# Four middle edge groups per layer leave the gather ring: three of their four blocks are fetched row by row from SyncE's queue

### What does this kernel compute?

```python
def _sage_conv(x, src, dst, W_l, b_l, W_r):
    msgs = x[src]
    agg = jax.ops.segment_sum(msgs, dst, num_segments=N_NODES)
    deg = jax.ops.segment_sum(jnp.ones((src.shape[0],), x.dtype), dst, num_segments=N_NODES)
    mean = agg / jnp.maximum(deg, 1.0)[:, None]
    return mean @ W_l + b_l + x @ W_r
...
h = jax.nn.relu(_sage_conv(x, src, dst, W1_l, b1, W1_r))
h = jax.nn.relu(_sage_conv(h, src, dst, W2_l, b2, W2_r))
return h @ W3 + b3
...
x = _layernorm(x + _L0_gnn_ref(x, edge_index, ...), axis=-1)
```

### What was edited?

Four middle groups per layer leave the ring, which has 300 groups then. In each of four stages one of them is multiplied into the dense bank `psD` at the stage's start, from a buffer `lone` of its own, and added to `acc` after eight ring groups, before the dense steps use the bank. Three of its four blocks are fetched by SyncE: the edge indices lie in one row of `tables`, SyncE loads them into registers and issues one DMA per row, 384 per lone group, sixteen between two dense steps of the stage before. The fourth block is one indirect DMA of GpSimd.

```diff
-TAIL_GROUPS = NGG - 4 - STAGE * (HW + 1) - STEPS + 8
+LONE = HW - 1
+G1 = G0 + (NGG - LONE) // 2
+BY_ROW = GB - 1
+LONE_POS = 200
+TAIL_GROUPS = NGG - LONE - 4 - STAGE * (HW + 1) - 8
...
+    d[:, D_POS + G1:D_POS + G1 + LONE] = LONE_POS
...
+        lone = sb("lone", [P, GB, RW])
+        lone_oh = sb("lone_oh", [P, GB, WN])
...
-        tables = sb("tables", [65, NGG * 4], I32)
+        tables = sb("tables", [98, NGG * 4], I32)
...
+        edge_rows = [tables[96 + k // 2:97 + k // 2, k % 2 * GB * P:(k % 2 + 1) * GB * P] for k in range(LONE)]
...
+            for k in range(LONE):
+                e = (G1 + k) * GB * P
+                sp.dma_start(edge_rows[k], src[e:e + GB * P].rearrange("(o e) -> o e", o=1)).then_inc(s_lone_idx, 16)
...
+            regs = [sp.alloc_register(f"sp_edge{k}") for k in range(32)]
+            def lone_rows(rows_dram, l, k, j0, j1):
+                if j0 == 0 and l * LONE + k:
+                    sp.wait_ge(s_lone_mm, l * LONE + k)
+                for j in range(j0, j1, len(regs)):
+                    n = min(len(regs), j1 - j)
+                    sp.load(regs[0:n], edge_rows[k][:, j:j + n])
+                    for e in range(j, j + n):
+                        at = sp.snap(regs[e - j], min_val=0, max_val=N - 1)
+                        sp.dma_start(lone[e % P:e % P + 1, e // P, 0:D], rows_dram[bass.ds(at, 1), :]).then_inc(
+                            s_lone_row[e // P], 16)
...
+            sp.wait_ge(s_lone_idx, 16 * LONE)
...
+                if f in (0, 2, 4):
+                    lone_rows(x, 0, 0, *{0: (0, 160), 2: (160, 320), 4: (320, BY_ROW * P)}[f])
...
-                    fallback(x, 2, 8)
+                    fallback(x, 2, 12)
...
+                if w + 1 < LONE:
+                    lone_rows(x, 0, w + 1, 0, 96)
...
+                    if w + 1 < LONE:
+                        lone_rows(x, 0, w + 1, 64 + 16 * t, 80 + 16 * t)
...
-            fallback(x, 8, STEPS)
+            fallback(x, 12, STEPS)
...
-            fallback(z_dram, 0, STEPS)
+            for t in range(STEPS):
+                fallback(z_dram, t, t + 1)
+                lone_rows(z_dram, 1, 0, min(24 * t, BY_ROW * P), min(24 * t + 24, BY_ROW * P))
...
+                    if w + 1 < LONE and t:
+                        lone_rows(z_dram, 1, w + 1, *((0, 96) if t == 1 else (64 + 16 * t, 80 + 16 * t)))
...
+            pool.memset(lone[:, :, D:RW], 1.0).then_inc(s_ring1, 1)
...
-                for g in range(NGG):
+                late = [8] + [(4 if l == 0 else -8) + STAGE * k + STAGE // 2 for k in range(1, LONE)]
+                for g in range(NGG - LONE):
+                    if g in late:
+                        k = late.index(g)
+                        n = (G1 + k + 1) * GB - 1
+                        if l * LONE + k:
+                            pool.wait_ge(s_lone_mm, l * LONE + k)
+                        if l == 0 and ready < len(src_parts):
+                            ready = len(src_parts)
+                            pool.wait_ge(s_cp, ready)
+                        pool.indirect_dma_start(
+                            lone[:, GB - 1, 0:D], None, rows_dram,
+                            bass.IndirectOffsetOnAxis(scol[:, n - C0:n - C0 + 1], 0)).then_inc(s_lone_pool, 16)
...
+            def lone_product(l):
+                W = RW if l == 0 else D
+                pe.load(lone_row, tab[0:1, bass.ds(pe.snap(lone_at, min_val=0, max_val=(NGG - 1) * 4), 4)])
+                pe.reg_add(lone_at, lone_at, 4)
+                pe.reg_add(lone_n, lone_n, 1)
+                pe.reg_add(lone_rows, lone_rows, 16 * P)
+                pe.reg_add(lone_turn, lone_turn, 16)
+                n = pe.snap(lone_n, min_val=1, max_val=2 * LONE)
+                landed = pe.snap(lone_rows, min_val=16 * P, max_val=2 * LONE * 16 * P)
+                turned = pe.snap(lone_turn, min_val=16, max_val=2 * LONE * 16)
+                passes = lone_row[2]
+                dense_free()
+                for b in range(BY_ROW):
+                    pe.wait_ge(s_lone_row[b], landed)
+                pe.wait_ge(s_lone_pool, turned)
+                with pe.If(pe.snap(unit) < pe.snap(passes)):
+                    with pe.Fori(1, pe.snap(passes, min_val=1, max_val=NW)):
+                        pe.wait_ge(s_ohx, pe.snap(extra, min_val=1, max_val=1 << 24))
+                        for b in range(GB):
+                            mm = pe.matmul(psD[0:WN, 0:W], lone_oh[:, b, :], lone[:, b, 0:W],
+                                           start=(b == 0), stop=(b == GB - 1))
+                        mm.then_inc(s_mmx, 1)
+                        pe.reg_add(extra, extra, 1)
+                pe.wait_ge(s_lone_oh, n)
+                for b in range(GB):
+                    mm = pe.matmul(psD[0:WN, 0:W], lone_oh[:, b, :], lone[:, b, 0:W],
+                                   start=(b == 0), stop=(b == GB - 1))
+                mm.then_inc(s_lone_mm, 1)
...
+                pe.reg_mov(lone_at, 4 * (G1 - G0))
...
+                        lone_product(l)
...
-                        four(general=(0, 1, 2, 3))
+                        four(general=(0, 1, 1, 2, 3, 3))
...
-                    with pe.Fori(0, HW):
+                    with pe.Fori(0, HW) as w:
+                        with pe.If(w < LONE):
+                            lone_product(l)
...
-                with pe.Fori(0, STEPS // 4 + (1 if l else -2)):
+                with pe.Fori(0, STEPS // 4 if l else 2):
...
+            def lone_place(w, off):
+                return v.snap(w, min_val=0, max_val=NW) * RW, v.snap(off, min_val=0, max_val=WN)
+            def lone_add(l, at, k):
+                W = RW if l == 0 else D
+                for shift, mask in ((0, upper), (RW, lower)):
+                    to = acc[0:WN, bass.ds(at + shift, W)]
+                    ins = v.scalar_tensor_tensor(out=to, in0=psD[0:WN, 0:W], scalar=mask[0:WN, bass.ds(k, 1)],
+                                                 in1=to, op0=ALU.mult, op1=ALU.add)
+                return ins
+            def lone_mark(l):
+                v.load(lone_row, tab[0:1, bass.ds(v.snap(lone_at, min_val=0, max_val=(NGG - 1) * 4), 4)])
+                w, off, passes, _ = lone_row
+                blk = v.snap(lone_at, min_val=0, max_val=(NGG - 1) * 4) + (G0 * GB - C0)
+                cols = dcol[:, bass.ds(blk, GB)].unsqueeze(2).to_broadcast([P, GB, WN])
+                at = iota[:, bass.ds(v.snap(off, min_val=0, max_val=WN) + (CJ + FN), WN)].unsqueeze(1).to_broadcast(
+                    [P, GB, WN])
+                with v.If(v.snap(unit) < v.snap(passes)):
+                    with v.Fori(1, v.snap(passes, min_val=1, max_val=NW)) as k:
+                        v.reg_add(extra, extra, 1)
+                        n = v.snap(extra, min_val=1, max_val=1 << 24)
+                        v.scalar_tensor_tensor(out=lone_oh[:], in0=cols, scalar=wt[:, bass.ds(k, 1)], in1=at,
+                                               op0=ALU.subtract, op1=ALU.is_equal).then_inc(s_ohx, 1)
+                        v.reg_add(there, w, k)
+                        place, cv = lone_place(there, off), v.snap(c, min_val=1, max_val=NGG + 1)
+                        v.wait_ge(s_mmx, n)
+                        v.wait_ge(s_ad[l], cv)
+                        lone_add(l, *place).then_inc(s_adx, 1)
+                        v.wait_ge(s_adx, n)
+                v.tensor_tensor(lone_oh[:], cols, at, ALU.is_equal).then_inc(s_lone_oh, 1)
+                v.reg_add(lone_at, lone_at, 4)
+                v.reg_add(lone_n, lone_n, 1)
+            def lone_sum(l):
+                n = v.snap(lone_n, min_val=1, max_val=2 * LONE)
+                place, cv = lone_place(*lone_row[0:2]), v.snap(c, min_val=1, max_val=NGG + 1)
+                v.wait_ge(s_lone_mm, n)
+                v.wait_ge(s_ad[l], cv)
+                lone_add(l, *place).then_inc(s_lone_ad, 1)
+                v.wait_ge(s_lone_ad, n)
+                v.sem_inc(s_dbank, 1)
...
+                v.reg_mov(lone_at, 4 * (G1 - G0))
...
-                        if i in general:
-                            fallback(l)
+                        for at in general:
+                            if at == i:
+                                fallback(l)
...
+                        lone_mark(l)
...
+                        lone_sum(l)
...
-                        four(general=(0, 1, 2, 3))
+                        four(general=(0, 1, 1, 2, 3, 3))
...
+                        with v.If(w < LONE):
+                            lone_mark(l)
...
+                        with v.If(w < LONE):
+                            lone_sum(l)
...
-                with v.Fori(0, STEPS // 4 + (1 if l else -2)):
+                with v.Fori(0, STEPS // 4 if l else 2):
...
-    nc = bacc.Bacc("TRN2", target_bir_lowering=False, num_devices=1)
+    nc = bacc.Bacc("TRN2", target_bir_lowering=False, num_devices=1, dynamic_dma_scratch_size=8192)
...

...
```

(18 more changed lines are left out.)

### What did one profiled run look like?

The page is one execution under the profiler, slowest core; times in us unless marked ns, Lnnn a source line. Parts: engine busy times, 40 slices in busy tenths (PEclk is TensorE's granted clock), DMA queues, the critical chain, the costliest instruction groups (busy, mean ns, idle before and its releaser), DMA issues.

```text
span 3924.0 us, 55770 instructions
## 1 busy us (share of the span) xinstructions
PE 2728.4 (70%) x11463; PEld 2162.7 (55%) x11464; DVE 1504.7 (38%) x3553; ACT 478.1 (12%) x1511; POOL 2312.9 (59%) x2439
## 2 busy tenths in 40 slices
PE   4565577767867777867765556776777777768765
PEld 2333355555656655656654445665656666656654
DVE  5454444444544444433322233322332332233322
ACT  2000000010000000000010111111112111111112
POOL 4445455555556656556664666666666666666664
PEclk7777788888888888888887788888888889888878
DMA  4233355556646656666664555655655656656643
GB/s 112 75 101 111 114 152 181 179 150 204 196 140 213 201 150 208 199 207 192 197 197 135 159 161 152 195 179 157 195 170 172 191 165 181 189 155 192 191 124 96
DMA packets 497280, 651.35 MB, mean 166 GB/s; under 512 B 185323, under 2 KB 415630, under 8 KB 493964
## 3 DMA queue, kind: packets, MB, share of 16 engines
q0 software_dynamic: 116736, 318.92, 27.0%
q1 hardware_dynamic: 298224, 254.51, 21.4%
q10 hardware_dynamic: 82204, 76.83, 6.6%
HBM read 579.62 MB, written 70.41 MB: 166 GB/s over the span
## 4 chain that ended last, share of the span: by engine, by line
issue 19%; DVEq 18%; another core or an unknown queue 13%; PE 10%; DVE 7%; POOL 3%; ACT 2%; DMA 0%; ACTq 0%
PE ps L537 6%; DVE acc L975 3%; DVEq L995 3%; POOL ring L445 3%; PE ps L614 2%; DVEq L975 2%; DVE oh L1020 2%; DVEq L1166 2%; DVEq L986 1%; DVEq L1047 1%; DVEq L1020 1%; DVEq L1017 1%; DVEq L981 1%; DVEq L1038 1%
## 5 line engine op out<-in xcount | busy, mean ns | idle before, releaser
L537 PE MATMUL ps<-ring,oh 128*125 128x257 f32 (+1 forms) x4864 | 1410.3, 441 | 633.4 <-DVE oh L1020 330.0
L445 POOL DMA_INDIRECT ring<-in_x,scol x1216 | 1160.9, 955 | 901.9 <-PE ps L537 408.3
L445 POOL DMA_INDIRECT ring<-z_rows,scol x1216 | 1151.4, 947 | 681.0 <-issue 339.5
L537 PEld LDWEIGHTS ps<-ring,oh 128*125 128x125 f32 x4864 | 1027.8, 218 | 929.3 <-issue 756.2
L975 DVE SCALAR_TENSOR_TENSOR acc<-ps,cf,acc x1224 | 543.3, 480 | 787.1 <-issue 589.6
L1020 DVE TENSOR_TENSOR oh<-dcol,ps 128x500 f32 x608 | 410.5, 675 | 607.4 <-issue 530.5
L614 PE MATMUL ps<-scratch 128*125 128x257 f32 (+1 forms) x2000 | 534.2, 410 | 75.4 <-issue 73.2
L614 PEld LDWEIGHTS ps<-scratch 128*125 128x125 f32 x2000 | 486.8, 298 | 120.1 <-issue 86.8
L588 PE MATMUL psB<-oh 128*128 (+1 forms) x546 | 195.0, 452 | 293.9 <-DVE oh L1073 199.8
L588 PEld LDWEIGHTS psB<-oh 128*128 (+1 forms) x546 | 49.1, 99 | 419.8 <-issue 399.7
L1376 ACT ACTIVATE work<-psT,b2c 128x125 f32<-128x125 f32 x200 | 62.0, 362 | 1444.1 <-remote 1231.6
(11 more groups left out here) (140 smaller groups left out, 1112.7 us busy)
## 6 DMA issues: line engine op xcount, KB each, us to landing
scratch<-counts SPq DMA_DIRECT2D x200, 312.5 KB
scratch<-in_x SPq DMA_DIRECT2D x114, 512.0 KB
scratch<-z_rows SPq DMA_DIRECT2D x114, 512.0 KB
counts<-scratch SPq DMA_DIRECT2D x25, 1250.0 KB
ring<-in_x,scol POOLq DMA_INDIRECT x1216
ring<-z_rows,scol POOLq DMA_INDIRECT x1216
scratch<-in_x SPq DMA_DIRECT2D x114, 128.0 KB
scratch<-z_rows SPq DMA_DIRECT2D x114, 128.0 KB
```

The lines of the kernel that those rows point to most:

```text
L445: pool.indirect_dma_start(ring[:, slot, b, 0:D], None, rows_dram, bass.IndirectOffsetOnAxis(scol[:, n - C0:n - C0 + 1], 0)).then_inc(rows[ ...
L537: mm = pe.matmul(psA[0:WN, bass.ds(bank, W)], oh[:, slot, b, :], ring[:, slot, b, 0:W], start=(b == 0), stop=(b == nb - 1))
```

### What were the times without the change?

| what | before |
|---|---|
| time, median of 3 runs | 3909.24 us (3899.5 to 3920.61) |
| profiled execution, time / span | 3925.77 us / 3924.0 us |
| granted TensorE clock, mean | 0.841 of full speed |
| TensorE busy | 2728.4 us (70%) |
| GpSimd busy | 2312.9 us (59%), 2432 gathers |
| VectorE busy | 1504.7 us (38%) |
| ScalarE busy | 478.1 us (12%) |
| GpSimd idle before a gather until TensorE's product, by the view of waits | 476.7 us, 128 times |
| GpSimd idle before a gather until "remote" (no releaser found) | 408.9 us, 174 times |
| GpSimd idle before a gather until "issue" | 660.3 us, 2128 times |
| TensorE idle before a group's product until VectorE's one-hot, 2500 to 3900 us | 173.4 us, 48 times |

### Did it help?

The edit cost 13.8% of the run time.

The change takes 4456.16 us (median of 10 runs, 4433.17 to 4470.39) where the kernel before takes 3912.36 us in the same runs: a ratio of 1.1384, 95% interval 1.1355 to 1.1414. The profiled execution has a span of 4455.2 us.

The account below looks back on a forecast made before the run. Neither engine alone was taken to bound the kernel: gathers run at the pace of GpSimd and of slots TensorE frees. 34 us saved less 12 us gives 22 us, so 3,887 us, range 3,845 to 3,950 us.

Parts of the forecast that it names:

- A stage's 384 rows take at most about 200 us, sixteen of them at most 8.5 us, most of it hidden: SyncE's row transfers, bounded by a block load's 0.53 us issue, within a stage of some 290 us; a row expected to cost less.
- 34 us saved by the shorter ring: GpSimd's gathers: 24 fewer in the run, 30 us less at 1.25 us each, 36 us at the mean pace.
- 12 us of the moved products on the path: Eight moved groups cost TensorE 14 us and VectorE 13 us in fuller stages; 12 us charged, since part fits in gaps.
- the halved descriptor space: GpSimd's 2.2 us pauses after every four gathers, not eight: 660 us more on GpSimd, 400 us reaching the end, about 4,300 us.

### Why was the prediction wrong?

**The main cause.** SyncE's instruction stream became the path. With the three blocks of each group fetched by GpSimd instead of by 384 SyncE rows the kernel took 1.0156 of the kernel before, with the rows 1.1384: most of the 13.8% hangs on the rows. They are in the same in-order stream as the loads of the dense steps, which came late: TensorE's dense matmuls idled 592 us for x and z rows (389.0 and 203.4 us), where before they idled 75.4 us in all, 73.2 us of it for nothing that the profile shows.

**"A stage's 384 rows take at most about 200 us, sixteen of them at most 8.5 us, most of it hidden": this step failed.** It took the 0.53 us issue of a block load as the most that a row can cost. A row is three instructions and takes 0.42 us while nothing disturbs it. But beside GpSimd's gathers single instructions of SyncE stall for 0.70 us, and most passages were disturbed in this way: 96 rows took 96.5 us, 1.0 us each, sixteen took 11.3 us in the median and up to 22.6 us, and a stage's 384 rows with the loads of their indices took 334 us, where the whole stage had taken 284 us. Sixteen rows and the loads beside them take more than the 12 us from one dense step to the next, and the 96 rows outlast the 57.5 us from one load to the next at a stage's start. The bound came from a row of another instruction; what was missing is that SyncE's own time per stage had to be summed as an engine's time is, with every instruction in it, at the pace that it has beside the gathers.

**It is the instructions, not the transfers.** With the same 3072 transfers of 1 KB from fixed rows, one instruction per row, the kernel took 1.0202 of the kernel before. With no transfer at all and four semaphore increments in the place of each row it took 1.0921. The same increments from a loop, with six recorded instructions per row, took 1.2277.

**"34 us saved by the shorter ring": of the right order, but not confirmed.** With the eight groups left out altogether the kernel took 0.9923 of the kernel before (0.9895 to 0.9952), 30 us less. That kernel lacks 32 gathers and the groups' arithmetic too, where the 34 us were for 24 gathers alone; by the same 1.25 to 1.48 us each, 32 gathers should have given 40 to 47 us.

**"12 us of the moved products on the path": far too small.** With the eight groups fetched by GpSimd and multiplied at the stage's start the kernel took 1.0156 of the kernel before, without them 0.9923: 2.3% or 90 us, against the 30 us saved. Of these 90 us the 24 gathers that this kernel has beyond the change can explain 30 us at 1.25 us each; that is an estimate, and it leaves 60 us, five times the 12 us and twice what the shorter ring gives. So the change would probably have been slower than the kernel before even with rows that cost SyncE nothing. The prediction summed instruction times (14 us on TensorE, 13 us on VectorE) and took the wait of one engine for the other as hidden. The 14 us were a misreading besides: the page of the kernel before counts 4864 products for 2432 gathered blocks, two for each, so the eight groups are 64 products and not 32, 28 us at 441 ns. With the groups fetched by GpSimd they kept TensorE busy for 30.0 us and it stood idle for 47.1 us before them, 30.4 us of it until VectorE's one-hot. How much of this reached the end stays open.

**The way to the other side that the prediction named, the halved descriptor space, was not the way.** The kernel before with that reserve alone took 0.9992 of itself. The time given for that way, 4,300 us, came near the measured one for another reason. GpSimd's pauses that end with no releaser found, the 2.2 us ones among them, did not become more frequent either: 160 in the change, 166 with the reserve alone, 174 before. So the reserve does not make them; what does was not tried.

**TensorE's clock followed.** From the load of the third dense step in layer two's first stage to that in the next, the granted clock was 0.77 of full speed, before 0.86; TensorE was busy for 209 of 373 us there, before for 203 of 284 us. With the rows on GpSimd the mean clock of the whole run is 0.836 again (before 0.841, the change 0.802). All matmuls together were busy for 2767.0 us in the change and for 2728.4 us before: the 38.6 us more are small beside the 531 us by which the span grew, so by this measure the clock is a small part of the loss.

### What carries over to other kernels?

An engine that only issues transfers has a time budget too: sum its instructions per stage, address arithmetic and moves included, at the pace that they have beside the other engines' work, and compare the sum with the spacing of the loads that stand behind them in its stream. SyncE waited for 2932 of 3924 us before, by the view of waits, and still could not take the rows: what counts is the room between one load and the next, 12 us in the steps and 57.5 us at a stage's start. The Trainium skill says in "DMA: Bandwidth & Descriptors", section "Rules for kernel authors", that many small transfers should be joined into a large one; here the transfers alone would have been bearable (1.0202 of the kernel before with one instruction for each), and the instructions that address them were not (1.1384).

### What did the runs show of the hardware?

SyncE's instructions run at two paces. Undisturbed, about 0.03 to 0.05 us lie between one and the next, and the whole row is 0.42 us. The Trainium skill gives about 50 ns for the sequencer's dispatch of a DMA on GpSimd's path ("DMA: Bandwidth & Descriptors", section "Anatomy of one DMA — SWDGE (gpsimd) path"). No run here shows that step on GpSimd; SyncE's quick gaps are of the same size. In other passages stalls of 0.70 us come, on address computations, moves, transfers, semaphore increments and loop instructions alike, and between them. The kernels with one, three, four and six recorded instructions per row took 1.0202, 1.1384, 1.0921 and 1.2277 of the kernel before. The order is not that of the counts alone: an undisturbed semaphore increment takes 0.06 us with its gap, so four of them are 0.24 us, while the three hold a transfer of 0.23 us and take 0.42 us.

The traces show when the stalls come: beside GpSimd's gathers. Of the 1940 stalls of 0.65 to 0.76 us in the change, 1906 lie within 2.5 us after the start of a gather; in the kernel with looped increments it is 2267 of 2298. Where no gather had started for 2.5 us, SyncE ran 4112 instructions at the quick pace (under 0.5 us each, less than 0.1 us after the one before) against 34 stalls in the change, and 9333 against 31 in the looped kernel. This agreement in time is no experiment: no run kept SyncE's instructions and took the gathers away.

What in a gather would hold SyncE back, or whether both follow something else, is not settled. Late reading of unrolled code was the theory, and it fell: a loop has the same stalls, and no instruction packet was under way from 2990 to 3055 us of its trace. In the change, with its unrolled code, instruction packets were under way in 6% of the microseconds with a stall and in 8% of the quick ones. The Trainium skill has the reading of straight code mostly hidden ("Runtime: NRT & Kernel Launch", section "Instruction fetch mechanics"), and these figures agree with that. All executions timed here were recorded by the profiler, so whether the writing of the records has a part in the stalls was not tried either.
